# Row sums from column tiles of ones, grouped loads of x and a new order of work in a gated delta-rule and mixture-of-experts kernel

## The edit

- The row sums: three matmuls of 32 columns of ones (stationary) with the 512 columns of squares or products moving, each into its own 32 partitions of one bank; ScalarE copies the 96 rows to SBUF, and four transposes turn them. Before, twelve matmuls with 128 moving columns.
- x: batch 0 is loaded alone, the rest in five groups of three during the first five steps. wo isn't awaited at the start but before its first use.
- The order of all engines' work in a step is new; turning the next x and fa, ga, beta now stand among other work.

```diff
-            for b in range(BATCH):
-                sp.dma_start(xall[:, b * NCH * HID:(b + 1) * NCH * HID]..., xt[:, b * NCH:(b + 1) * NCH, :]).then_inc(s["x_in"], 16)
...
-                sp.wait_ge(s["x_in"], 16 * (b + 1))
+            load_x(0, 1)
...
+                def next_x():
+                    if isinstance(i, int) and i < XPARTS:
+                        sp.wait_ge(s["x_in"], 16 * (i + 1))
+                        load_x(1 + i * (BATCH - 1) // XPARTS, 1 + (i + 1) * (BATCH - 1) // XPARTS)
...
+                def sums_evict():            # ScalarE
+                    act.wait_ge(s["sums_mm"], i + 1)
+                    act.wait_ge(s["t1_done"], i + 1)
+                    act.activation(w_sb[0:3 * SUMS, :], b_v[0:3 * SUMS, :], ACT.Copy).then_inc(s["sums_ev"], 1)
...
-            pe.wait_ge(s["wo_in"], 16)
...
-                def sums(t):
-                    if t == 0:
-                        if B:
-                            pe.wait_ge(s["vt_ev"], iB + 1)
-                        pe.wait_ge(s["conv_done"], 3 * i + 3)
-                    if t < 2:
-                        pe.wait_ge(s["sq_done"], 2 * i + t + 1)
-                    else:
-                        pe.wait_ge(s["qk_prod"], i + 1)
-                        at = NCH * t + n
-                        ins = pe.matmul(b_v[:, at:at + P], chunk(y3[t], n), ones[:, :], start=True, stop=True)
+                def sums():
+                    if B:
+                        pe.wait_ge(s["vt_ev"], iB + 1)
+                    pe.wait_ge(s["conv_done"], 3 * i + 3)
+                    pe.wait_ge(s["sq_done"], 2 * i + 2)
+                    pe.wait_ge(s["qk_prod"], i + 1)
+                    pe.sem_inc(s["pe_go"], 1)
+                    for t in range(3):
+                        ins = pe.matmul(b_v[SUMS * t:SUMS * (t + 1), :], ones[:, 0:SUMS], y3[t][:, :],
+                                        start=True, stop=True)
+                    ins.then_inc(s["sums_mm"], 1)
+                def turn_sums():
+                    pe.wait_ge(s["sums_ev"], i + 1)
                     for n in range(NCH):
+                        ins = pe.transpose(b_v[:, n * 3 * SUMS:(n + 1) * 3 * SUMS], w_sb[0:3 * SUMS, n * P:(n + 1) * P],
+                                           ident[0:3 * SUMS, 0:3 * SUMS])
+                    ins.then_inc(s["sums_turned"], 1)
```

More of the change, by code:

```diff
@@ L25 @@
 LAG = 3
+XPARTS = 5
+SUMS = 32
 NHEAD = BATCH * HEADS
@@ L179, in delta_moe @@
         fabs e_done f_read w_done nr_done ln_done t1_done t2_done decay_done sg_done
-        sums_mm tk_done raw_done rec_done sc_done rinv_done tot_step tot_done
+        sums_mm sums_ev sums_turned pe_go tk_done raw_done rec_done sc_done rinv_done tot_step tot_done
         kq_ready kl_ready kcopy lvl_mm lt_done low_done qk_ev at_init t_upd tt_upd
@@ L233, in _, with load_x @@
             xt = x.rearrange("b (n p) d -> p (b n) d", p=P)
-            for b in range(BATCH):
[L235 to L239, removed]
-                sp.wait_ge(s["x_in"], 16 * (b + 1))
+            def load_x(first, last):
+                sp.dma_start(xall[:, first * NCH * HID:last * NCH * HID].rearrange("p (n d) -> p n d", d=HID),
+                             xt[:, first * NCH:last * NCH, :]).then_inc(s["x_in"], 16)
+            load_x(0, 1)
+            for p in range(2):
+                sp.dma_start(par[p][:, :], params[p]).then_inc(par_in[p], 16)
             sp.dma_start(wo_sb[:, :].rearrange("p (h d) -> p h d", d=HID), wo.rearrange("h p d -> p h d")
@@ L288, in blocks_to_pool @@
                     sp.sem_inc(s["sp_go"], 1)
+                if B:
+                    next_params()
                 if D:
@@ L295, in step @@
                     blocks_to_pool()
-                    next_params()
+                next_x()
             supersteps(sp, lambda bn, first: None, step)
@@ L449, in step @@
                     eliminate(iD, 10)
-                    eliminate(iD, 11)
-                    eliminate(iD, 12)
                 if B:
@@ L454, in step @@
                 if D:
+                    eliminate(iD, 11)
+                    eliminate(iD, 12)
                     eliminate(iD, 13)
@@ L461, in step @@
                     softplus_low()
+                    softplus_high()
                 if B:
                     kl_update(3)
-                if A:
-                    softplus_high()
-                if B:
-                    kl_update(4)
                 if A:
@@ L472, in step @@
                     totals(4)
+                if B:
+                    kl_update(4)
+                if A:
                     totals(5)
                     totals(6)
+                    totals(7)
+                next_rstd()
                 if B:
                     kl_update(5)
-                if A:
-                    totals(7)
                 if C:
@@ L482, in step @@
                     first_columns(iB)
+                if A:
+                    q_times_k()
+                if B:
                     eliminate(iB, 1)
+                    eliminate(iB, 2)
                     kl_update(6)
-                    eliminate(iB, 2)
                     eliminate(iB, 3)
@@ L488, in step @@
                     eliminate(iB, 5)
-                if A:
-                    q_times_k()
-                if B:
                     eliminate(iB, 6)
@@ L494, in step @@
                     eliminate(iB, 8)
+                    eliminate(iB, 9)
                 if A:
                     inverse_norms()
-                next_rstd()
-                if B:
-                    eliminate(iB, 9)
             rstd_of("bn_var", "bn_rs", 0)
@@ L693, in turned_k @@
                     act.activation(kT[pB][:, :], b_x[:, 0:3 * P], ACT.Copy).then_inc(s["kt_ev"], 1)
+                if B:
+                    k_copy()
                 if C:
                     w_evict(0)
-                if B:
-                    k_copy()
                 if A:
                     tap0(0, "q_mm")
-                    tap0(1, "k_mm")
                 if C:
@@ L704, in step @@
                 if A:
+                    tap0(1, "k_mm")
                     softplus_exp()
                     softplus_max()
+                    softplus_ln()
                     tap0(2, "v_mm")
-                    softplus_ln()
                 if C:
@@ L714, in step @@
                     lt16_scale()
+                if A:
+                    decay()
+                if N:
+                    turned_x(nb, 0)
                 if D:
                     tt16_evict()
-                    x_evict(4)
                 if C:
                     w_evict(3)
[L720 to L723, removed]
                 if D:
-                    x_evict(5)
-                    tt_evict(4)
+                    x_evict(4)
+                if N:
+                    turned_x(nb, 1)
                 if A:
@@ L729, in step @@
                     silu(1)
+                if C:
+                    output_squares()
+                if N:
+                    fa_evict(nb)
+                if D:
+                    tt_evict(4)
+                    x_evict(5)
+                if A:
+                    silu(2)
+                    square(0)
+                if N:
+                    ga_evict(nb)
                 if B:
@@ L732, in step @@
                 if A:
-                    square(0)
                     square(1)
@@ L740, in step @@
                 if A:
-                    silu(2)
                     gate()
                 if N:
[L744 to L747, removed]
                     beta_exp(nb)
+                if A:
+                    sums_evict()
                 if B:
@@ L849, in kq_update @@
                     dve.wait_ge(s["kq_ready"], (LEVELS + 1) * iB + l + 1)
+                    if not C:
+                        dve.wait_ge(s["lvl_mm"], LEVELS * iB + l + 1)
                     if l == 0:
@@ L925, in scales @@
                 def scales():
-                    dve.wait_ge(s["sums_mm"], i + 1)
+                    dve.wait_ge(s["sums_turned"], i + 1)
+                    col = b_v[:, 0:NCH * 3 * SUMS].rearrange("p (n t c) -> p t n c", t=3, c=SUMS)
                     after(dve, s["rinv_done"], i - 1)
-                    dve.tensor_scalar(tk[p][:, :], b_v[:, 0:8], P * EPS_QK, None, ALU.add).then_inc(s["tk_done"], 1)
-                    dve.tensor_copy(dg[p][:, :], b_v[:, 8:12]).then_inc(s["raw_done"], 1)
+                    dve.tensor_scalar(tk[p][:, :].rearrange("p (t n) -> p t n", t=2), col[:, 0:2, :, 0], P * EPS_QK, None,
+                                      ALU.add).then_inc(s["tk_done"], 1)
+                    dve.tensor_copy(dg[p][:, :], col[:, 2, :, 0]).then_inc(s["raw_done"], 1)
                     dve.wait_ge(s["tk_done"], i + 1)
@@ L985, in next_moments @@
                     if nb is not None and h == HEADS - 3:
-                        dve.wait_ge(s["x_in"], nb * 16 + 16)
+                        dve.wait_ge(s["x_in"], 16 * (1 + XPARTS))
```

(124 more changed lines are left out.)

## The program it belongs to

```
q, k, v = silu(conv4(x @ Wq.T)), ...          # per head, 128 wide
q = scale**2 * q * rsqrt(mean(q*q) + eps);  k = scale * k * rsqrt(mean(k*k) + eps)
g = -exp(A_log) * softplus(x @ Wfa.T @ Wfb.T + dt_bias);  beta = sigmoid(x @ Wb.T)
S = S * exp(g_t);  delta = beta_t * (v_t - k_t @ S);  S = S + k_t (x) delta;  o_t = q_t @ S
out = rmsnorm(o) * o_norm_w * sigmoid(gate);   x = x + out @ Wo.T
x = x + moe(layernorm(x))                     # 8 experts, top 2, and a shared one
```

## Baseline

| what | value |
|---|---|
| time, median of 3 (lowest to highest) | 5362.73 us (5358.38 to 5371.95) |
| profiled execution, its span | 5360.98 us, 5359.2 us |
| TensorE busy, granted clock | 4957.4 us (93%), 0.976 |
| VectorE, ScalarE, GpSimd busy | 3775.5 (70%), 3289.2 (61%), 2882.2 us (54%) |
| TensorE in 135 to 4600 us: busy | 4169.6 of 4465 us |
| TensorE idle ahead of next_fa, next_ga, next_beta in 135 to 4500 us | 10.3 us each, 15 times |

### Its profile

The page is one execution under the profiler, slowest core; times in us unless marked ns, Lnnn a source line. Parts: engine busy times, 40 slices in busy tenths (PEclk is TensorE's granted clock), DMA queues, the critical chain, the costliest instruction groups (busy, mean ns, idle before and its releaser), DMA issues.

```text
span 5359.2 us, 114813 instructions
## 1 busy us (share of the span) xinstructions
PE 4957.4 (93%) x30720; PEld 3937.7 (73%) x30720; DVE 3775.5 (70%) x8897; ACT 3289.2 (61%) x7088; POOL 2882.2 (54%) x6210
## 2 busy tenths in 40 slices
PE   3999999999999999999999999999999997999999
PEld 2778787877787878787878777777777786555555
DVE  2777777777777878686877777786777784555555
ACT  2767676767676767676777767676777673111111
POOL 1766666666575757666666656666666673000000
PEclk9999999999999999999999999999999997999999
DMA  2111111111111111111111111111111111000000
GB/s 89 35 31 40 29 38 31 38 33 36 35 35 31 39 29 37 31 37 33 35 36 35 36 31 36 33 36 33 36 35 36 33 37 38 8 12 8 12 12 12
DMA packets 214188, 173.47 MB, mean 32 GB/s; under 512 B 146432, under 2 KB 164096, under 8 KB 213376
## 3 DMA queue, kind: packets, MB, share of 16 engines
q1 hardware_dynamic: 213504, 165.49, 10.9%
HBM read 119.03 MB, written 46.40 MB: 31 GB/s over the span
## 4 chain that ended last, share of the span: by engine, by line
PE 72%; issue 10%; POOL 7%; ACT 4%; DVE 3%; DMA 3%; POOLq 1%; SPq 0%; DVEq 0%; ACTq 0%
PE bank L1346 12%; PE bank L1559 9%; PE bank L1257 9%; PE bank L1368 6%; PE bank L1312 5%; PE bank L1569 4%; PE bank L1327 4%; PE bank L1394 3%; POOL rm L399 2%; POOL mul L395 2%; PE bank L1271 2%; PE bank L1409 2%; PE bank L1265 2%; DMA lx<-blocks_in 2%; PE bank L1381 2%
## 5 line engine op out<-in xcount | busy, mean ns | idle before, releaser
L376 POOL TENSOR_TENSOR kl<-kl,tot 128x256 f32<-128x256 f32 x768 | 502.1, 654 | 820.0 <-PE bank L1346 634.7
L1346 PE MATMUL bank<-kq,kl 128*128 128x128 f32 x6144 | 858.4, 282 | 71.1 <-DVE kq L854 45.0
L1346 PEld LDWEIGHTS bank<-kq,kl 128*128 128x128 f32 x6144 | 750.6, 192 | 122.5 <-issue 86.9
L1257 PE MATMUL bank<-xT,par 128*128 128x512 f32 x1536 | 771.7, 599 | 6.2 <-DVE xall L981 5.8
L399 POOL TENSOR_TENSOR rm<-rm,mul 32x14 f32<-32x14 f32 (+6 forms) x1792 | 579.1, 323 | 140.3
L395 POOL TENSOR_TENSOR mul<-pm,rm 32x14 f32<-32x14 f32 (+6 forms) x1792 | 516.4, 288 | 136.3 <-issue 36.4
L854 DVE TENSOR_TENSOR kq<-kq,tot 128x512 f32<-128x512 f32 x768 | 533.2, 694 | 0.0
L981 DVE TENSOR_TENSOR xall<-xall,bank 128x512 f32 (+1 forms) x256 | 175.7, 687 | 413.5 <-PE bank L1327 411.9
L864 DVE COPY_PREDICATED AT<-mask,bank 128x256 f32<-128x256 uint32 x896 | 466.4, 521 | 0.0
L838 DVE COPY_PREDICATED lx<-mask,bank 128x256 f32<-128x256 uint32 x512 | 296.4, 579 | 213.7 <-PE bank L1346 213.6
L356 POOL TENSOR_TENSOR rstd<-rstd,minus_half 128x4 f32<-128x4 f32 x32 | 32.3, 1008 | 739.1 <-DVE rstd L801 739.1
(11 more groups left out here) (173 smaller groups left out, 12854.0 us busy)
## 6 DMA issues: line engine op xcount, KB each, us to landing
par<-params_dram SPq DMA_DIRECT2D x128, 519.0 KB, 3.5
blocks_out<-lx SPq DMA_DIRECT2D x128, 256.0 KB, 2.0
lx<-blocks_in SPq DMA_DIRECT2D x128, 256.0 KB, 2.8
xall<-x_dram SPq DMA_DIRECT2D x16, 512.0 KB, 3.8
pm<-blocks_out SPq DMA_DIRECT2D x512, 8.0 KB
blocks_in<-rm SPq DMA_DIRECT2D x512, 8.0 KB
out_dram<-xall SPq DMA_DIRECT2D x16, 512.0 KB, 2.9
lx<-ffn_dram SPq DMA_DIRECT2D x1, 3456.0 KB, 11.0
```

The source lines that it names most:

```text
L376: pool.tensor_tensor(halves(kl[:, :], w)[:, :, 0, :], src, totr.broadcast_to([P, SEQ // (2 * w), w]), ALU.mult).then_inc(s["kl_ready"], 1)
L1257: ins = pe.matmul(bank[t][:, :], par[p][:, at:at + P], chunk(xT, kt, SEQ), start=kt == 0, stop=kt == KT - 1)
L1346: ins = pe.matmul(dst[:, :, n], chunk(left, n), right[:, :, n, :, 1, :], start=True, stop=True)
```

## Expected

TensorE, busy 93% between 135 and 4500 us, was taken to bound the kernel. The terms gave 5363 - 56 - 55 - 50 - 15 = 5187 us, a little less for fuller overlap: 5180 us, range 5095 to 5275.

## Timing with the edit

| kernel | time, median (lowest to highest) | granted clock, profiled run |
|---|---|---|
| before | 5361.31 us (5358.38 to 5371.95) | 0.976 |
| after | 5108.56 us (5106.18 to 5110.86) | 0.988 |

The account below looks back on a forecast made before the run.

Parts of the forecast that it names:

- Start: Before the first step: TensorE can start near 15 us instead of 71.3, with wo awaited later and x grouped; 56 us off.
- Batch change: TensorE's fifteen waits for evictions of turned x, fa, ga and beta, 70 us; spread among other work, some 50 go.
- What the new sums cost TensorE: Row sums in each of 128 steps: 2.85 us against 3.28 with partial tile overlap, 0.43 us a step or 55 us.
- The waits of the new order: TensorE's wait of the products with T for the residual, 61.1 us, and the rest: new order may save 15 us.
- The readiness of the three operands: Way to slower: later sums await all three products and a copy, another 1 us each step, 130 us; chance slower 0.06.

## Looking back

### Why the prediction came out as it did

The main cause of the 253 us is the batch change: in the last head's step of each batch, turning the next x and projecting fa, ga and beta used to run as one chain through one PSUM bank. With only this chain spread among other work the kernel took 5222.8 us instead of 5356.9, 134 us less. With the earlier start as well it took 5174.1 us instead of 5352.5: these two make 178 of the 253 us. The other 74 us come from the new sums together with the rest of the new order, and they are not in the ordinary steps: those took 31.5 us before and after.

- **Start, 56 us: right.** It was forecast that TensorE would start near 15 us instead of 71.3. It started at 14.69 us, and the first projection came at 29.7 instead of 86.2. In the times the loads and the later wait for wo gave 44 us beside the spread batch change, which is 56 within the noise of the two runs; their profiled spans differ by 57 us.
- **Batch change, 50 us: mis-sized.** The forecast took only TensorE's waits for the evictions, 70 us in 15 changes, and expected to save 50. It left out the clock. Where TensorE idled for these evictions the granted clock fell to 0.5: of the 48.5 us of such a step 10.2 us on average were at 1.2 GHz, from 6.8 to 17.1 us. The four records that project fa then take 3.7 us, and 1.9 us at the full 2.4 GHz. Spread, the granted clock is 1.00 in the whole step, which takes 38.7 us, 9.8 us less: 4.2 us of idle time, and nearly all of the rest is the clock, as 10.2 us at half clock do the work of 5.1. The Trainium skill, "TensorE: Matmul & The Clock Gate", Part 1, says that the clock is gated by how busy the engine has been, activity releasing it. The trace agrees: around one change the granted clock was 0.83 with the idle chain and 1.00 without it.
- **What the new sums cost TensorE: mis-sized.** The forecast was that the records of one tile would hinder each other, so that six records take four lengths, 1.8 us, and that turning takes eight records, 1.05 us. Measured, the three tiles run side by side, two rounds in 0.99 us, and the turning is four records in 0.33 us. That a transpose is one record the kernel before shows too: 16 batches of eight make the 128 records that turn x. The old sums were put at 3.28 us from the busy time of their groups, whose records' tails overlap the next group; from start to start they take 2.7 us. So a group's busy time over its count is not what a record costs here, and the sums take TensorE 1.35 us a step less, not 0.43. The Trainium skill, "TensorE: Matmul & The Clock Gate", Part 3, "Measured speedup vs the span model", has 2.38 times for three column tiles of 512 columns. The trace comes near: six such records one after the other, at 0.43 us each (four of a projection take 1.72 us), would be 2.58 us, an estimate, so the 0.99 us are 2.6 times faster.
- **The waits of the new order, a gain of 15 us: the wrong sign.** With the old sums in the new order the kernel took 5261.1 us (95.7 us less than its kernel before), while the earlier start and the spread batch change in the old order give 178.4 us: the rest of the new order costs 83 us. Three waits of TensorE on evictions by ScalarE are new, each about 0.4 us in nearly every step; the wait of the products with T for the residual, 61.1 us before, only falls to 33.2 us. In an ordinary step of the kernel after, the sums take 1.35 us less, and 1.0 us more of waiting and 0.4 us more of TensorE's other groups take it back.
- **Not in the forecast at all: the new order shortens the last two steps of a batch.** With only the early start and the spread batch change, in the old order, the last but one took 1.7 us more than an ordinary step and the last 7.2 us more; with the old sums in the new order it was 0.1 and 4.7 us. In the kernel after it is 0.0 and 4.8 us. That is 15 x 4.1, some 60 us, of the 64 us by which the profiled executions of the first and the last of these three differ. In the ordinary steps the new sums (1.28 us less) and the new order (1.31 us more) cancel. Which moved call shortens these two steps was not separated.
- **The readiness of the three operands was named only as the way to a loss, and it is real.** The forecast had 1 us more of waiting in each step if the later sums waited for all three products. In the old order with the new sums alone the kernel took 5495.6 us, slower by 2.5%: TensorE waited 1.5 us in a step for the product of q and k. With that product moved ahead, and start and spread too, it waited 1.3 us for the square of k and took 5225.5 us, 51 us more than with the old sums. So the order, at a cost of 83 us by itself, is what lets the sums give 157 us (5108.6 against 5261.1 us, each taken from its own kernel before): 74 us net.

The predicted total is 71 us off, and that is mostly the batch change: 84 us too little for it, against 12 us too much for the start by the times. Sums and order came out at 55 + 15 = 70 us where the net was 74 by luck, as every part of it was another: 157 us from the sums, 83 us lost by the order.

### What to carry to other kernels

Look at the rare step first: a chain of small matmuls and evictions through one bank, 15 times in 128 steps, here cost nearly twice its waits of 70 us, since its idle time was followed by half the clock: spreading it gave 134 us, and the new sums, done in every step, 74 us with the order around them. Look also at which steps got shorter, not only at the total: here the net gain of a change to every step lay in the two steps at the end of a batch. Before merging matmuls that were spread out, look at when each operand is ready: the merged ones start at the last. When groups overlap, measure work from start to start in the timeline, not by the groups' busy time.

### What was not expected of the hardware

Three fp32 matmuls of 32 stationary columns into different partitions of one bank start within 0.02 us (0.04 us in the second round) and run side by side in both of their rounds: 0.99 us for 3 x 512 columns, where one 512-column matmul of a projection takes 0.86 us. The transposes of 96 rows appear as one record each and take 0.33 us for four. A gap of 2.6 us in TensorE's work, with four short groups and waits of 0.3 to 0.7 us behind it, was followed by 6.8 to 17.1 us at half clock, in each of 15 batch changes.
